# A preparation stage among the first pieces, and a new order of pieces and spare products on all engines

## The diff under test

All that stood ahead of the first piece goes into a stage "z" (prep) of two to four pieces on PE, DVE, ACT and POOL, placed by letters in `ORDER`. The biases stay f32: one row is loaded into a zeroed buffer, and a product with an f32 matrix of ones, put ahead of the data's product, replaces the bf16 product behind it (front, out and the two gates). The identity and the constant -0.5 come in a small first transfer, the other constants after the front weights; the first 128 rows of x come alone. The spare products multiply `onesb` with itself. All five strings and `FILL` are new; `FILL` sums to 608 in place of 585.

```diff
-        "sfffsggsffssggssfssgsfsssssgsssfssssssgsssssgsfsssgosoososssossffgssoossosasasasgsssaassasasas..."   # PE
+        "sfffggffssszgzgsfsssgsssfsssgsssfsssssssgssssgsfsssgososssooossffssgososssassgaasssaasassasass..."
-        "fffffssssssssssssssfsssssfssss..."   # DVE
+        "zzffzzfffsssssssssssssssfsssss..."
-        "ffffffffffgfgssfffffgfgfffffsgfgfsfffggff..."   # ACT
+        "ffffffffffgsgffffffsgzzfgfffffsfggzsffffg..."
-        "ffffggfggggfffgggfggggfggffgggg..."   # POOL
+        "zffffggfggggfffgzgggfggggzzfffg..."
...
-    woT, bias, onesb = sb([128, 128]), sb([128, 520], BF16), sb([128, 128], BF16)
+    woT, bias, onesb = sb([128, 128]), sb([128, 520]), sb([128, 128], BF16)
...
-                w.wait_ge(*loaded("bf"))
+                w.wait_ge(*PV.at("b1", 0))
             for _ in range(idle[0]):
-                e.matmul(b[:, 0:512], identb[:, :], mup[:, 0:512], start=True, stop=True)
+                e.matmul(b[:, 0:512], onesb[:, :], onesb[:, :].unsqueeze(1).to_broadcast([128, 4, 128]), start=True, stop=True)
...
         def front(c):                                    # PE
...
-            w.wait_ge(*f.A.at("xt", c))
-            w.wait_ge(*loaded("front"))
-            free()
-            e.matmul(b[:, 0:384], f.xt[c % 2][:, :], wq[:, :], start=True, stop=False)
-            w.wait_ge(*PV.at("b8", 0))
-            e.matmul(b[:, 0:384], onesb[:, :], bias[:, 0:384], start=False, stop=True).then_inc(*f.P("qkv"))
+            w.wait_ge(*loaded("bias"))
+            w.wait_ge(*loaded("cst"))
+            free()
+            e.matmul(b[:, 0:384], ones, bias[:, 0:384], start=True, stop=False)
+            w.wait_ge(*f.A.at("xt", c))
+            w.wait_ge(*loaded("front"))
+            e.matmul(b[:, 0:384], f.xt[c % 2][:, :], wq[:, :], start=False, stop=True).then_inc(*f.P("qkv"))
...
-        for j in range(2):                               # PE, ahead of its first piece
-            b = bank(("prep", j), PA.at(f"pw{j}", 0))
-            w.wait_ge(*loaded("pal"))
...
+        def prep(c):                                     # PE, two pieces
+            for j in range(2):
+                yield
+                b = bank(("prep", j), PA.at(f"pw{j}", 0))
+                w.wait_ge(*loaded("pal"))
...
+        def prep(c):                                     # DVE, four pieces
+            n3 = norms[:, :].rearrange("p (k j) -> p k j", j=16)
+            yield
+            e.memset(n3[:, :, 6:8], 0.0).then_inc(*PV("ez"))
...
+            yield
+            w.wait_ge(*loaded("cst"))
+            e.tensor_scalar(negk[:, :], keep, -1.0, 3.0e38, ALU.add, ALU.mult).then_inc(*PV("nk"))
...
+            w.wait_ge(*loaded("pal"))
...
+        def prep(c):                                     # ACT, three pieces
+            for j in range(2):
+                yield
+                w.wait_ge(*PP.at(f"pw{j}", 0))
+                e.activation(palW[:, 512 * j:512 * j + 512], bk.of["prep", j][:, :], ACT.Copy, scale=2.0).then_inc(*PA(f"pw{j}"))
+            yield
+            w.wait_ge(*loaded("dec"))
...
+        def prep(c):                                     # POOL, four pieces
+            yield
+            e.memset(bias[:, :], 0.0).then_inc(*PG("bz"))
+            e.memset(one8[:, :], 0.0).then_inc(*PG("zo"))
+            w.wait_ge(*PG.at("bz", 0))
+            e.dma_start(bias[0:1, :], t["bias"]).then_inc(wsem["bias"], 16)
...
-        x_load(0, 0)                                     # SP
-        e.dma_start(cst[:, :], t["cst"]).then_inc(wsem["cst"], 16)
+        e.dma_start(X[:, 0, :], t["x"][0:128, :]).then_inc(x0ld, 16)
+        e.dma_start(cst[:, 0:130], t["cst"][:, 0:130]).then_inc(wsem["ident"], 16)
...
```

More of the change, by code:

```diff
@@ L101 @@
 LN_V, LN_G, LN_A, LN_P = ["bs", "ba"], ["lr", "xn"], ["xt"], ["T"]
-STAGE = {"f": "front", "g": "gram", "s": "scan", "o": "out", "a": "ffn2", "p": "pal", "h": "near", "m": "mix", "b": "ffn4", "l":
+STAGE = {"z": "prep", "f": "front", "g": "gram", "s": "scan", "o": "out", "a": "ffn2", "p": "pal", "h": "near", "m": "mix", "b": "ffn4", "l":
          "lin", "c": "ffn6", "d": "dec", "e": "ffn8"}
@@ new lines @@
+        "sopsgssoosossgsossssssoosssassaasfpssspaasaasapasfssgmsmpspssmsgmspossmmmmpfoossmmmmspsoosmsmgssppmmosomsmms"
+        "mssfafssaassassasasasmaasgssgsmmsmmmmmspmmsspommssoossoofsssmmmmssgoopsmmspmmmsaasagmmmsgmsmpsmmasaasmmmfsma"
+        "aasfsssbbbspmmmmmmpsmsbpmbbpsbssbbmmmssmlsolsgossooollsllfsssmmllmmsgsmlsmlopmsmposmcscccaccssmmmgccsamcsamf"
+        "ssmssmddsmddsadammmpasfgsaadssdsgapsddssbbpmobsgmsmmfsoobbbpmmmpmboobbsmmmmsssllsgssmmmossllllmspollmmspagmp"
+        "llsamagccmssmpcccmmsmcssmccsmcfmssmmesseeeeammseespsaddaseedsddfaaassmmgmmmmddddbsbmpbomssmmmmspoooobsbbsfmm"
@@ new lines @@
+        "sbbbssmmlpsolpsmsopslslllllmmgsamaasmmmlmslgmmmsmcsccfmmmsacmaaccsscsccsfsaaaseeeeeessdmmpmmeedbsseddssmbmmm"
+        "dpbsopgpmmmmsddddbbobosbbboosgmlfsslssssllsollosllmmmpssmlglspamspsaacmmmmsmmccgcmcssmcsmcccsmaeasmmeeeemads"
+        "mfsedesdddaaeassefsmmmmmspmmmdddgdsbbbssmmmsmpppsofbosbosoobbbbmsgssmmmssmpsllossoppmmmsslpalllllasfmmgmmagl"
+        "smlmsmmfscammmmccsacascccssscaaacssmgpseeesmmmmmmmeedsemmmsmesdssddbdebbeospsfddddososbpbboobgbbssmmmmssmllo"
+        "ssmmmmmsmmlolpsllsppapllagsmsammmpllfsgmsmmamcfsccscccascsccassaaaesseedeemssedeesbesdmmmsbmddbsmpmmpoggsmsm"
@@ new lines @@
+        "mmdddobdossbboomssbbbmmmssmmmmpsmmlslsomsposmpslsllllsalaspasflslmmmmcccpcccgmsmmmsgcccsaaasedeeememsemmmasa"
+        "aeesdmmmsesddbsbpdspbsdmdddsmmmsogbboossfboobsbbmfssmmslmlmposmmsosppssmmlllasllmmlsgaaspsmfllmmgmsgccmcsmmc"
+        "smmccsapcaasccaaasseeseeeessmmdseedssesddsmmmdpmmbbmsbopmsfmddddmmbbbsoobbbososmfsglslmssmomosspllllssllppsm"
+        "mssmmllafpgccmsmmcscccmmmcgsccasmmeamseemmmgessdeedesesdsadsgdesamamsfdmmmdaadsmmmsdsamsmmmbosbsbsooosopspbb"
+        "bfpbmbbmmssmosmmmlmmsslmspomgfsslslllsmsllspmgmlmlsmapmcsacsccmccssmmsassccsscsppgegmemmmmdmmmdeededmmmmsmae"
@@ new lines @@
+        "esdesaaeaasoaddsddsgsbbbsmsoosoospbsmbbspmsbbbmmmsmmsppmomslmoplsmmsslllllalsmmaalsmlmsmmsppccscccccscceeees"
+        "meedmmassmmemeadeasdddaaasmmsmmmmbddbssddbmmmpompoobbboobbbmmmmpmmmmllmmppllolllloppalmlmaacccmmcmmcccccaaae"
+        "ddeemmdddeemmaaaememmmeddddebbbpmmmpmbbbmmmbbmbpmsmmppspbmmmmlbblmpmmllllmblbblmbblblmmmmlclccccllllccllccld"
+        "eedeleeddmmeedmmmmmmeemmmmmccccmmddddbmbbccmmmmmmbmbmbccbbbcmmlmmlmmmmddeddeeellllelldeemmmmmmmemlemlddddmmm"
+        "ccccbccbbcccbbbbbbedeeeelldedeellllllddellccccccddddcccedddedeedeedeedddeeeeeeeeee",
@@ new lines @@
+    "ACT":
+        "ffffffffffgsgffffffsgzzfgfffffsfggzsffffggffffsffgoooooooffsgfffoasaaaasgagppffppsfffpoppgosoooppogoosapaaaf"
+        "asaffffgmpmspfpgmmpoppppppfffsffoooooposfmgmmommmffaaaaspffaammfsgmgsppooooofffooffmmmmfoppgpppppspaaaaagmgp"
+        "mmsmammffffbbmmbbbfbpmpslollgoooolofsfffflfmmlommsglpppoppppccccccccaccccgccammsaaafmmpdddddamfmffsgmgmfbspo"
+        "bbbbffffgofboopmpooolllgmmmlolmpppplpgpaflacapaccsgsccccacmcccccmcmmfeeeeeseeaeeeempeedpmdedddmmfffbgfbopmsb"
+        "bbpoooobfommoffffmmpplplsolppplllaagaaalmgmpmcsmcccfcfcaccmmcppcccccmffmfeeeeeeeseeeeedeebddddfmbsbbbopgpboo"
+        "oooglomflffflfflollmmppmpslpgpaapcaacccccacgsmccccmcccmmaeeeeeeedpememeefddeesddmmefmpfffbgbbbppbopffffsffbo"
+        "ooooogmmmmlppposllpppaplllgafaaalgmmmmffcfcmacscccccccmccccmmfgpepeeeeeeeemdeeeeddsddbebbbofbffffspoobopoogo"
+        "mmmmllflppopllppppaalgmaapmmmlsagfcmmfcaffcccpccccccscccmesemeeeedeeeededeeefbbddpbbospgmbgobooooommmmppplll"
+        "oppplalslaaapfffflafmmmscccccmcccccccgmgccmammeeepfdeeeeeeeeeeeddddbppbpsbbmbobgooofooofmffmmlspmlplsoppppfl"
+        "allagaaffppffflammgcgccmmccccccccamcccsmmmeeeeeeeeeeedespeeddddpbbmbpbbobffooooooffmfglllmsomppmfplllppplafp"
+        "ffgfsfcccccccccmccmccgcammeaeeeeafemasegpdeeeeeddeesddammpmgfmobbbbbooooobpoffpfmfmmmoslllppgppfsfffflllmpgl"
+        "mmmfapccacccccccscmccaaccapmmpmggeeedddeemeedeeedmaeeseepobgbbbmbsoooopbmpmoopppppolllpmmsllalmmaalaapscmccp"
+        "ccmcccccccccmmeeeeeeeeeedeeaeeddddpmbbbbmbompmmpoboopooopplllmpppmolllppalmamaaccacccccccccccmcammmdedededde"
+        "epeeeeeeeeebmbbbpbbpmmmmpppppppblbbbllbpmlmlbmlmlmlmllccccccccclclcccclmmldeeeeddeeedeeeedeeemcmcccpcccmmbcm"
+        "bbbcbbcccccmlmmmlldmmddeeddmemleeeeleeleeeeemlcccccccbccccbbbbcccbeedeeeeeleellddeeedeellldlccccccccccccccde"
+        "edddedeeeeeeeeeeeeeeeeeeeeeeeee",
@@ new lines @@
+    "POOL":
+        "zffffggfggggfffgzgggfggggzzfffgggggoofooooofoogggaffpgpppppggogohgoooooooagfhhhhhhhhhhgghhhpgfhppppffopgoggo"
+        "oofhooooamhfmhgghhhmhhhhhhhpgghhfooppppfooooooogfgpagggghhhhhhhhmmbggpmhhfhhhhhppflpfooplllolllooloooopcgagg"
+        "ghhfhdhhhhghhhgdddfdmmghhhbhmfgfohgpogofoogpgloooplpollpgllplalgcgghhhhhhhhhhehhdmmhhdmdddbpfoggoffphoppoopo"
+        "olooplllggllallgfcgghhhhhmghhmemdhhhhhbfpdfddpdpohhofgloooooholllplolgpllagpgchhhggghhhefhdmmhhhddmddhhbfgpf"
```

(159 more changed lines are left out.)

219 lines of the change are left out of this document (59 added, 160 removed).

## The program it belongs to

```python
q, k, v = split(x @ Wq.T + bq), split(x @ Wk.T + bk), split(x @ Wv.T + bv)   # 16 heads of 8
q, k = l2norm(q), l2norm(k)
def step(state, (q_t, k_t, v_t)):            # 2048 steps, one after the other
    v_old  = einsum('bhd,bhde->bhe', k_t, state)
    delta  = clip(v_t - v_old, -1, 1)
    state += clip(0.9 * k_t[..., :, None] * delta[..., None, :], -1, 1)
    ...
    return state, clip(einsum('bhij,bhj->bhi', state, q_t), -1, 1)
out = outs @ Wo.T + bo
```

## Baseline

| | before |
|---|---|
| median of 3 runs | 1444.58 us |
| the profiled execution, its own time | 1443.48 us |
| its span in the trace | 1441.7 us |
| PE busy | 1234.3 us, 86% |
| DVE busy | 1043.7 us, 72% |
| POOL busy | 976.9 us, 68% |
| ACT busy | 789.6 us, 55% |
| spare products (L523) | 585, 178.0 us |
| chain that ended last, by engine | POOL 36%, PE 27%, issue 16%, DVE 11%, ACT 5%, DMA 1% |

### Profiler output for the unedited kernel

The page is one execution under the profiler, slowest core; times in us unless marked ns, Lnnn a source line. Parts: engine busy times, 40 slices in busy tenths (PEclk is TensorE's granted clock), DMA queues, the critical chain, the costliest instruction groups (busy, mean ns, idle before and its releaser), DMA issues.

```text
span 1441.7 us, 47112 instructions
## 1 busy us (share of the span) xinstructions
PE 1234.3 (86%) x18481; PEld 801.0 (56%) x18481; DVE 1043.7 (72%) x4444; ACT 789.6 (55%) x2119; POOL 976.9 (68%) x1398
## 2 busy tenths in 40 slices
PE   3787787888998998998799989988898989888986
PEld 1233444555556565655556565655656665656654
DVE  2778878888777877887677787978888785564532
ACT  1232243556566565757455556748475557556754
POOL 2553768787967677786767687786857577765541
PEclk9877687999999999999879999999999999999999
DMA  6000001001000000000000000000001010101000
GB/s 175 1 2 5 28 13 30 23 15 28 10 27 11 20 17 9 25 13 20 13 24 13 8 26 8 26 11 19 17 4 34 6 37 9 33 15 30 4 3 7
DMA packets 27208, 29.54 MB, mean 20 GB/s; under 512 B 12097, under 2 KB 22114, under 8 KB 26978
## 3 DMA queue, kind: packets, MB, share of 16 engines
q0 software_dynamic: 8304, 16.73, 4.2%
q1 hardware_dynamic: 18674, 9.71, 2.4%
HBM read 25.10 MB, written 2.29 MB: 19 GB/s over the span
## 4 chain that ended last, share of the span: by engine, by line
POOL 36%; PE 27%; issue 16%; DVE 11%; ACT 5%; DMA 1%; POOLq 0%; DVEq 0%; ACTq 0%
POOL sb L1826 9%; POOL sb L1691 5%; POOL sb L1688 3%; DVE ps L1006 2%; PE ps L523 2%; POOL sb L1838 2%; PE ps L741 2%; POOL sb L1758 2%; POOL sb L1725 2%; DVE ps L998 2%; POOL sb L1867 2%; POOL sb L1892 2%; PE ps L573 2%; PE ps L685 2%; POOL sb L1858 1%
## 5 line engine op out<-in xcount | busy, mean ns | idle before, releaser
L1826 POOL DMA_INDIRECT sb<-table,sb x240 | 246.2, 1026 | 81.0 <-issue 50.7
L1006 DVE TENSOR_TENSOR_SCAN ps<-ps,sb 128x47 f32<-128x47 f32 (+3 forms) x1024 | 271.0, 265 | 29.9 <-ACT sb L1415 1.7
L998 DVE TENSOR_TENSOR ps<-sb,ps 128x24 f32<-128x24 f32 (+3 forms) x1024 | 193.1, 189 | 14.7
L523 PE MATMUL ps<-sb 128*128 128x512 bf16 x585 | 178.0, 414 | 6.6 <-ACT sb L1623 3.0
L1688 POOL TENSOR_TENSOR sb<-sb 128x1 f32<-128x1 f32 x128 | 74.4, 581 | 129.6 <-DVE sb L941 128.8
L1691 POOL TENSOR_SCALAR sb<-sb 128x128 f32<-128x128 f32 x128 | 102.7, 802 | 13.6
L587 PE MATMUL ps<-sb 32*32 32x32 f32 x2032 | 69.7, 208 | 46.0 <-DVE sb L978 45.1
L1339 ACT ACTIVATE sb<-ps 128x128 f32<-128x128 f32 x128 | 35.1, 277 | 129.1 <-PE ps L542 128.6
L587 PEld LDWEIGHTS ps<-sb 32*32 32x32 f32 x2032 | 40.9, 108 | 116.1 <-DVE sb L978 81.8
L598 PEld LDWEIGHTS ps<-sb 32*32 32x32 f32 x2032 | 41.2, 108 | 96.1 <-DVE sb L1014 57.6
L947 DVE TENSOR_TENSOR sb<-ps,sb 128x128 f32<-128x128 f32 x112 | 32.1, 287 | 76.4 <-PE ps L868 25.5
(11 more groups left out here) (307 smaller groups left out, 3574.9 us busy)
## 6 DMA issues: line engine op xcount, KB each, us to landing
sb<-table,sb POOLq DMA_INDIRECT x240
sb<-in_cs SPq DMA_DIRECT2D x16, 128.0 KB
table<-sb SPq DMA_DIRECT2D x17, 64.0 KB, 1.5
sb<-in_x SPq DMA_DIRECT2D x4, 256.0 KB, 10.7
sb<-dscr SPq DMA_DIRECT2D x64, 2.0 KB
out<-sb SPq DMA_DIRECT2D x16, 64.0 KB
sb<-in_mdn POOLq DMA_DIRECT2D x1, 512.0 KB, 9.6
sb<-in_wex SPq DMA_DIRECT2D x1, 512.0 KB, 5.3
```

The lines of the kernel that those rows point to most:

```text
L523: e.matmul(b[:, 0:512], identb[:, :], mup[:, 0:512], start=True, stop=True)
L998: e.tensor_tensor(at(psP, p + ROW - 3 - 2 * m, [ROW, 3], [2, m], [1, 2]), AC[:, row(n, k), :, HIST - 2 * m:HIST].rearrange("p r (a b) -> p ...
L1006: e.tensor_tensor_scan(at(psD, 16 + k + COMB * skip, [COMB, 3 * ROW - skip]), at(psP, p + skip, [1, 3 * ROW - skip]), Q[:, i % 32, skip:3 ...
L1826: e.indirect_dma_start(GA[:, k, :], None, table[0:128 * i + 128, :] if i else table0, bass.IndirectOffsetOnAxis(u[:, k:k + 1], 0)).then_in ...
```

## Expected

The prediction took the change to act mostly on the first 44 us, a chain of waits. 1444.6 - 16.5 + 5 + 1.5 = 1434.6 us, leaned to 1432, 8 times in 10 between 1416 and 1447.

## On the chip

Run time went up by 1.8%.

The change made the kernel slower: 1471.04 us (median of 10 runs, 1463.94 to 1485.45) against 1445.26 us (10 runs), a ratio of 1.0178 with a 95% interval of 1.0147 to 1.021. The prediction was 1432 us with a range of 1416 to 1447.

The account below looks back on a forecast made before the run.

Parts of the forecast that it names:

- The first 44 us are a chain of waits: Head of the kernel: with x alone first, the first norm starts at about 5 us, the scan near 27.5, 16.5 us earlier.
- 16.5 us of it reach the end: Whole kernel: the scan's earlier start was subtracted in full, 16.5 us, from 1444.6 us, before losses were added.
- The f32 bias products, 20 us of work: TensorE, all tiles: f32 bias products add about 20 us of work, part of which delays something; 5 us given back.
- The further spare products mostly fill waits: Long middle: 23 further spare products of 0.3 to 0.4 us each, with the new order, cost 1.5 us.
- the likeliest case: Long middle: the new order fits it a little better, taking the sum of 1434.6 us to 1432.
- The strongest way to slower: Middle limited by TensorE: early start ends in waits, 20 us of f32 products add fully, clock falls more often; 1455 us.

## Afterwards

### Why the prediction was wrong

**The main cause.** The change was forecast to make the kernel faster, 1445 to 1432 us, and made it slower, 1471 us. What decided it is where the new `FILL` puts the spare products, the products that nothing reads and that TensorE makes ahead of some pieces of its work. With the new sequence of pieces and all 602 spare products, but these moved to pieces before which TensorE waits, the kernel took 1441.25 us against 1471.04, 29.8 us less, with nothing else changed. How long TensorE waits ahead of each piece was read from the same sequence without spare products: 331 of the changed kernel's 602 stand ahead of pieces with under 0.1 us of such a wait. With the sequence of the kernel before (and the preparation early in it) it is 80 of 585.

The traces show two costs. How the 29.8 us divide between them was not measured.

First, spare products hold up ready work. At 507.87 us of the changed kernel nine of them last 3.00 us, while the scan's product behind them had its data at 508.2, and VectorE idled 1.50 us for it. Adding up, over the trace, the part of each batch of spare products that ran after the next product's last wait had ended, and that was followed by it at once, gives 143 us in the changed kernel, 37 us before and 44 us with the 602 moved. This sum is read from semaphore events; it is an estimate of TensorE's time and not time of the kernel. The scan's own products are a small part of it: VectorE waited 126.9 us for them in the changed kernel, and still 117.4 us with the 602 moved.

Second, they are missing where TensorE waits, and the clock is lower. In the profiled executions the granted clock was 0.892, against 0.924 before and 0.926 with the 602 moved. As the clock is either 1.2 or 2.4 GHz, the changed kernel ran 320 us at 1.2 GHz (twice 1 - 0.892, times the span of 1480.9), that with the 602 moved 213 us. Between these two traces, whose spans differ by 38.3 us (the profiled execution of the changed kernel was 12 us above its median), the time in which TensorE ran anything but spare products alone falls from 1131 to 1095 us, its idle time from 215 to 187, and spare products with nothing beside them take 26 us more: 36 + 28 - 26 = 38.

With no spare product at all the clock was 0.82 in both orders, though TensorE was busy for 81% of the span. The Trainium skill ("TensorE: Matmul & The Clock Gate", Part 1: The HAM clock gate) says that the throttled state is the default and that TensorE's recent activity releases it. The traces agree in direction: the clock was 0.82 with no spare product, 0.892 with over half of 602 ahead of pieces that wait for nothing, and 0.926 with all 602 at waits. The Trainium skill ("TensorE: Matmul & The Clock Gate", Terms) takes as the penalty the throttled time times the share of clock lost. By it, as an estimate, the 107 us between the two kernels would cost 53 us. The traces have 36 us less time of real products, and the measurement decides.

**Point by point.**

- *The first 44 us are a chain of waits, and the scan starts near 27.5 us.* Right in kind, too small in size: the first norm ran at 2.8 us and not 5, and the scan started at 23.1 us. The palette weights had landed by 14.4 us, not 19, so the reciprocal that waits for them ran at 14.36.
- *16.5 us of it reach the end, less 5 us for the f32 bias products.* The sum came out in one kernel, and partly by luck. With the pieces and spare products in the old order and the preparation early in it, the kernel took 1432.76 us, 12 us under before. But with the preparation at the head of that order it took 1443.15 us and its scan started 19 us later, so only 10.4 of 19 us arrived, and the rest of the change, f32 products included, cost nothing that could be measured (ratio 1.0005 to before, 0.9971 to 1.0038).
- *The f32 bias products, 20 us of work, give back 5 us.* They are more work than that: count times mean length adds up to 44 us in the changed kernel and 15 us before, 29 us more. Bf16 products took 10.7 us off the changed kernel and 4.9 us off the one with the old order; both intervals overlap with those of the f32 kernels, so the size, if it is clear of noise at all, is 5 to 11 us, the forecast at its lower edge.
- *The further spare products mostly fill waits, and they and the new order count for 1.5 us of loss; the likeliest case even leans on a middle that the new order fits better.* This is the step that failed. It was taken from the sum of `FILL`, 608 against 585 (602 were made, as six digits' worth stands at pieces that take no bank and is dropped), and not from where its digits stand. The new sequence and the new `FILL` together cost 38 us (1471.04 against 1432.76 with the old ones): about 30 us by the places of the spare products, and what is left, 8 us (1441.25 against 1432.76), by the sequence. That the sequence costs anything is not shown in the times: 1441.25 and 1432.76 have intervals that overlap (0.9938 to 0.9998, 0.9904 to 0.9968), as have the two kernels without spare products, 12 us apart, and the two with 459 and 454 placed by one rule, 4 us apart. All three pairs differ the same way, though, and in the traces of the first two pairs the last tile of the scan starts 21 us later with the new sequence.
- *The strongest way to slower: TensorE sets the pace, the f32 products come on top, the clock falls more often, 1455 us.* The sign was right, and the clock did fall (0.892 against 0.924), but the f32 products were not the reason. With these same products and the old order the kernel was faster than before.

Tried in no run: new strings on one engine beside old ones on the others, and moving only some of the 331. So which engine's sequence carries the remaining 8 us, and which spare products cost most, stays open.

### What to carry to other kernels

Spare work that keeps a clock up belongs to one sequence of pieces and one set of durations. When the order changes, place it again: run the sequence once without it, read the idle time ahead of each piece, and put it there. This rule mended the bad places here and brought nothing where the places were good (1437.47 us against 1432.76). The count tells little: the same 602 products were worth 21 us in one placing and 51 in the other (1491.86 without any), and 459 at waits did as well as 602 (1441.87 and 1441.25 us).

A lead won at the start should be followed tile by tile through the trace. If it melts a little at many tiles, look for something that is paid at every tile and not for a stall.

Idle time just ahead of a spare product does not tell whether it stands well. It was 5.2 us in the slow kernel and 6.6 us in the kernel before; what told them apart is the wait ahead of the same piece in a run without spare products.

### What the runs showed of the hardware

- A TensorE that is busy for 81 to 82% of the span, in short products with short waits between them, was granted a mean clock of only 0.82. In the old order 585 spare products raised it to 0.92, and the kernel took 1432.76 us in place of 1480.28.
- What the spare products multiply made no difference that these runs can tell. With an all-ones matrix times itself the clock was 0.93 and the kernel took 1443.15 us; with an identity times weights it was 0.924 and 1445.26 us. The first of these kernels also has the other changes, the f32 bias products among them, but the old order.
